# A graph network's convolution stage: the next group's centring, transpose and product stand ahead of the node pass

**Trace summary.** One profiled execution on the slowest core, in us unless ns is written; L12 is line 12 of the kernel. 1 busy time (PEld: TensorE's weight loads), 2 busy tenths in 40 slices (PEclk: granted clock), 3 DMA queues, 4 the chain that ended last, 5 costly groups with the idle time before them and its releaser, 6 DMA issues. The chain is left out here.

```text
span 4833.3 us, 35304 instructions
## 1 busy us (share of the span) xinstructions
PE 2080.2 (43%) x7610; PEld 1471.9 (30%) x7610; DVE 3361.1 (70%) x9509; ACT 1204.3 (25%) x2584; POOL 3559.6 (74%) x3174
## 2 busy tenths in 40 slices
PE   4066666631222221224666676444444343333330
PEld 2033333321111111112444444344433233333320
DVE  7188888754555556556777777588888587777775
ACT  2033333311222222221222222222222222222222
POOL 7777777755777777776777777677777677777765
PEclk9588777865555555556666666655555555555555
DMA  7522232333333333332333333356555355455548
GB/s 281 224 65 89 82 91 79 91 122 88 101 92 100 95 98 102 91 86 62 66 63 62 65 66 65 69 141 141 138 132 131 84 138 109 105 121 117 112 93 336
DMA packets 396081, 530.44 MB, mean 110 GB/s; under 512 B 248681, under 2 KB 281498, under 8 KB 381146
## 3 DMA queue, kind: packets, MB, share of 16 engines
q0 software_dynamic: 166208, 97.04, 15.4%
q1 hardware_dynamic: 102458, 228.53, 14.5%
q10 hardware_dynamic: 127200, 202.61, 12.4%
HBM read 337.20 MB, written 190.72 MB: 109 GB/s over the span
## 5 line engine op out<-in xcount | busy, mean ns | idle before, releaser
L1270 POOL DMA_INDIRECT sums<-e_part,sum_at x392 | 621.4, 1585 | 182.9 <-issue 111.9
L1248 PE MATMUL e_psV<-e_V,e_same 128*128 128x33 f32 x1176 | 310.6, 354 | 336.0 <-ACT e_part L1994 294.8
L1404 PE MATMUL e_psB<-e_WB,e_hT 128*128 128x512 f32 x392 | 323.8, 922 | 241.9 <-DVE e_prod L1468 241.9
L288 PE MATMUL e_psT<-ident,e_h 128*128 128x128 f32 x294 | 100.5, 406 | 715.1 <-ACT e_h L1830 311.9
L1248 PEld LDWEIGHTS e_psV<-e_V,e_same 128*128 128x128 f32 x1176 | 269.8, 280 | 402.5 <-issue 291.3
L1250 PE MATMUL e_psV<-e_V,e_cross 128*128 128x33 f32 x1764 | 386.3, 354 | 0.0
L288 PE MATMUL e_psT<-ident,H 128*128 128x128 f32 x98 | 33.8, 448 | 773.9 <-ACT H L281 773.9
L1270 POOL DMA_INDIRECT square_sums<-e_part,square_at x196 | 309.1, 1577 | 72.0 <-issue 58.6
L1250 PEld LDWEIGHTS e_psV<-e_V,e_cross 128*128 128x128 f32 x1764 | 353.4, 279 | 0.0
L605 PE MATMUL e_psX<-e_WB,e_hT 128*128 128x425 f32 x392 | 251.5, 733 | 138.4 <-DVE e_prod L745 115.1
L913 POOL DMA_INDIRECT maxes<-e_new,max_at x196 | 223.5, 1140 | 93.6 <-issue 66.0
(11 more groups left out here) (312 smaller groups left out, 7886.9 us busy)
## 6 DMA issues: line engine op xcount, KB each, us to landing
H<-softmax ACTq DMA_DIRECT2D x33, 1632.0 KB, 8.1
softmax<-H ACTq DMA_DIRECT2D x1, 53312.0 KB, 146.3
e_nA<-maxes ACTq DMA_DIRECT2D x33, 1584.0 KB, 9.1
maxes<-zeros SPq DMA_DIRECT2D x49, 1056.0 KB, 6.0
sums<-zeros SPq DMA_DIRECT2D x49, 528.0 KB
e_keys<-keyT_src SPq DMA_DIRECT2D x98, 256.0 KB, 3.5
e_keys<-keyT_dst SPq DMA_DIRECT2D x98, 256.0 KB, 3.6
d_S<-square_sums SPq DMA_DIRECT2D x17, 792.0 KB, 9.1
```

What stands on the lines that cost most here:

```text
L288: last = self.nc.tensor.transpose(psT[:, n, :], rows.rearrange("p a f -> p (a f)"), self.M.ident[:, :])
L1248: last = nc.tensor.matmul(psV[:, j, :], same[:, j, :], V[:, j, 0:width], start=True, stop=j == G - 1)
L1270: nc.gpsimd.indirect_dma_start(out=sums, out_offset=rows_at(at, G * g + j), in_=part[g % 2][:, j, :], in_offset=None, compute_op=ALU.add). ...
L1404: nc.tensor.matmul(psB[j % 2][:, :, :].rearrange("p f b -> p (f b)"), hT[:, 0, :], WB2[:, j, :, :].rearrange("p f b -> p (f b)"), start=Tr ...
```

**Timings so far.**

| | before |
|---|---|
| device time, median of 3 | 4838.95 us (4832.16 to 4841.31) |
| profiled execution | 4835.07 us, span 4833.3 us |
| VectorE busy, share of the span | 3361.1 us, 70% |
| GpSimd busy | 3559.6 us, 74% |
| TensorE busy | 2080.2 us, 43% |
| ScalarE busy | 1204.3 us, 25% |
| 3100 to 3800 us: VectorE / GpSimd / TensorE / ScalarE busy | 582.8 / 508.4 / 319.1 / 183.3 us of 700 |
| 3100 to 3800 us: granted TensorE clock | 0.53 |

**Computes.**

```python
def gcn_conv(X, edge_index, W, b, n):
    src, dst = (edge_index[0], edge_index[1])
    loops = jnp.arange(n)
    row = jnp.concatenate([dst, loops])
    col = jnp.concatenate([src, loops])
    deg = jax.ops.segment_sum(jnp.ones(row.shape, X.dtype), row, num_segments=n)
    dinv = jax.lax.rsqrt(jnp.maximum(deg, 1.0))
    h = X @ W
    msg = h[col] * (dinv[col] * dinv[row])[:, None]
    return jax.ops.segment_sum(msg, row, num_segments=n) + b
...
h = jax.nn.relu(gcn_conv(X, edge_index, W, b, n))
e = jnp.abs(h[src] - h[dst]) ** P
s = jax.ops.segment_sum(e, src, num_segments=n)
...
return jnp.tanh(mean)
```

**Modification.** The part of a group that takes its gathered rows up to the product with the weight is now a function `rows`. On VectorE, `rows(g + 1)` (add, sum, centre) stands behind group g's last multiply and ahead of the node step. On TensorE, `rows(g + 1)` (transpose, product) stands behind the sums of group g and ahead of the node step. On ScalarE, `rows(g + 1)` (square, relu, copy of the transposed rows) stands behind the root of group g. Behind it comes the copy of the sums of group g itself, where before it was the sums of group g - 1 that were copied at this place, then `nodes.sync` and the node step. `part` has three buffers in this stage instead of two.

```diff
@@ -1267,7 +1267,7 @@
         pool.wait_ge(part_ready, g + 1)
         pool.nop(nofuse=True)
         for j in range(G):
-            nc.gpsimd.indirect_dma_start(out=sums, out_offset=rows_at(at, G * g + j), in_=part[g % 2][:, j, :],
+            nc.gpsimd.indirect_dma_start(out=sums, out_offset=rows_at(at, G * g + j), in_=part[g % len(part)][:, j, :],
                                          in_offset=None, compute_op=ALU.add).then_inc(landed, 16)
 
     for g in range(depth):
@@ -1784,7 +1784,7 @@
         same = [sb(f"same{u}", [P, G, P]) for u in range(2)]
         cross = [sb(f"cross{u}", [P, len(CROSSED), P]) for u in range(2)]
         V = [sb(f"V{u}", [P, G, W]) for u in range(2)]
-        part = [sb(f"part{u}", [P, G, W]) for u in range(2)]
+        part = [sb(f"part{u}", [P, G, W]) for u in range(D)]
         psT = ps("psT", [P, 1, P])
         psR = ps("psR", [P, G, F])
         psV = ps("psV", [P, G, W])
@@ -1821,49 +1821,50 @@
 
         @block.scalar
         def _(act):
-            def front(g, u, i):
+            def rows(g, u, i):
                 act.wait_ge(x_in[u], 16 * G * (i + 1))
                 wait(act, V_ready, g)
                 nc.scalar.activation(droot[:, :], R[u][:, :, F], ACT.Sqrt, bias=M.ones[:, 0:1]).then_inc(droot_ready, 1)
                 act.wait_ge(norm.centred, g + 1)
                 nc.scalar.activation(norm.sq[:, :, :], norm.diff[:, :, :], ACT.Square).then_inc(norm.squared, 1)
                 nc.scalar.activation(norm.h[:, :, :], norm.diff[:, :, :], ACT.Relu, scale=LN_GAIN).then_inc(norm.h_ready, 1)
-                norm.take_root(act, g)
                 act.wait_ge(hT_psum, g + 1)
                 nc.scalar.activation(hT[:, :], psT[:, 0, :], ACT.Copy).then_inc(hT_ready, 1)
 
             def body(g, u, i):
-                if live(g):
-                    front(g, u, i)
-                if live(g - 1):
-                    act.wait_ge(sums_ready, g)
-                    wait(act, landed, 16 * G * (g - 2))
-                    copy_out(act, g - 1)
+                norm.take_root(act, g)
+                if live(g + 1):
+                    rows(g + 1, (g + 1) % 3, (g + 1) // 3)
+                act.wait_ge(sums_ready, g + 1)
+                wait(act, landed, 16 * G * (g - 2))
+                nc.scalar.activation(part_of(part, g), psV[:, :, :], ACT.Copy).then_inc(part_ready, 1)
                 if g:
                     nodes.sync(act, (g - 1) // 3, (g - 1) % 3)
                 nodes.scalar(act, i, u)
 
-            def copy_out(act, g):
-                nc.scalar.activation(part_of(part, g), psV[:, :, :], ACT.Copy).then_inc(part_ready, 1)
-
             nodes.sync(act, 0, 0)
-            for g in range(NG + 1):
+            rows(0, 0, 0)
+            for g in range(NG):
                 body(g, g % 3, g // 3)
 
         @block.tensor
         def _(pe):
+            def rows(g):
+                norm.transpose(pe, psT, g, hT_psum)
+                pe.wait_ge(hT_ready, g + 1)
+                wait(pe, V_ready, g)
+                nc.tensor.matmul(psR[:, :, :].rearrange("p a f -> p (a f)"), hT[:, :], M.W3B[:, :],
+                                 start=True, stop=True).then_inc(psR_ready, 1)
+
             def body(g, u, i):
-                if live(g):
-                    norm.transpose(pe, psT, g, hT_psum)
-                    pe.wait_ge(hT_ready, g + 1)
-                    wait(pe, V_ready, g)
-                    nc.tensor.matmul(psR[:, :, :].rearrange("p a f -> p (a f)"), hT[:, :], M.W3B[:, :],
-                                     start=True, stop=True).then_inc(psR_ready, 1)
-                    pe.wait_ge(V_ready, g + 1)
-                    wait(pe, part_ready, g)
-                    sum_equal(nc, psV, same[g % 2], cross[g % 2], V[g % 2], W).then_inc(sums_ready, 1)
+                pe.wait_ge(V_ready, g + 1)
+                wait(pe, part_ready, g)
+                sum_equal(nc, psV, same[g % 2], cross[g % 2], V[g % 2], W).then_inc(sums_ready, 1)
+                if live(g + 1):
+                    rows(g + 1)
                 nodes.tensor(pe, i, u)
 
+            rows(0)
             for g in range(NG):
                 body(g, g % 3, g // 3)
 
@@ -1872,12 +1873,14 @@
             s = Steps(dve, s_dve, 0)
             sn = Steps(dve, nodes.steps, 0)
 
-            def body(g, u, i):
+            def rows(g, u, i):
                 dve.wait_ge(x_in[u], 16 * G * (i + 1))
                 x = M.X[:, 0, cols(g), :]
                 s.done(nc.vector.scalar_tensor_tensor(x, R[u][:, :, 0:F], 0.0, x, ALU.max, ALU.add))
                 s.sync()
                 norm.centre(s, x)
+
+            def body(g, u, i):
                 dve.wait_ge(keys_in[u], 16 * (i + 1))
                 wait(dve, sums_ready, g - 1)
                 equal_keys(nc, nodes.key, g, keys[:, u, :, :], same[g % 2], cross[g % 2]).then_inc(keys_free, 1)
@@ -1908,7 +1914,7 @@
 
 
 def part_of(part, g):
-    return part[g % 2][:, :, :]
+    return part[g % len(part)][:, :, :]
 
 
 def square_edges(nc, t, M):
```

**Outcome.** Run time went up by 0.9%.

| | before | after |
|---|---|---|
| device time, median of 4 | 4836.74 us (4832.16 to 4841.31) | 4880.28 us (4878.51 to 4881.05) |
| ratio | | 1.009, 95% interval 1.0075 to 1.0106 |
| span of the profiled execution | 4833.3 us | 4876.8 us |
| VectorE busy | 3361.1 us | 3371.1 us |

The account below looks back on a forecast made before the run. The prediction took VectorE to bound the convolution stage: minus 57 us of product wait and 112 us of added node-pass waits gave +55 us, shaded slightly to a forecast of 4885 us, range 4850 to 4912.

Parts of the forecast that it names:

- VectorE sets the time of the stage: Convolution stage: VectorE bounds it, busy for 583 of 700 us, with GpSimd close behind.
- The wait for the product: VectorE's wait for the product with the weight, convolution stage: 56.7 us over 49 groups, nearly all removed, minus 57 us.
- The fade would be late: First node step: exponential ready 8.3 us behind the multiply, wanted after 3.5 us; VectorE waits 4.8 us in each of 16 chunks.
- The root of the third node step: Third node step: root comes at about 7.0 us, wanted after 4.8 us with the centring; 2.2 us more wait.
- The sum of the terms: Whole kernel: 112 us of added node-pass waits against minus 57 us gives +55 us, shaded slightly for overlapping issues.
- The node loads: Node pass: loads are issued about 5 us later and just arrive in time.
- The strongest way to the other side: Convolution stage: ScalarE's delay hides behind VectorE's work; GpSimd and landings cap the gain near 25 us, 4814 us; faster: 0.16.

**Why the prediction was right.**

The main cause of the measured outcome: the kernel became 43.5 us slower (4836.74 to 4880.28 us) because ScalarE, which runs its instructions in order, now reaches its part of the node pass only behind the 20 sum matmuls of the group. VectorE, the engine that sets the time of this stage, waits for it there, 74.0 us for the exponential (the fade) and 24.0 us for the root over 16 chunks of nodes. That is more than the 56.7 us wait for the product with the weight that the change removed. With only the exponential, square and relu of the node step moved ahead of that wait, the kernel took 4822.97 us, 57 us less.

- VectorE sets the time of the stage, said the prediction, although GpSimd has more busy time in the whole span. Right. The change in VectorE's waits gives the time within 3 us in all five changed kernels: +45.0 us for the change (measured +43.5); +113.8 us with the copy of the sums in their own step alone (+114.4); -9.3 us for the change with the exponential, square and relu ahead (-11.9); +42.2 us for the change with the copy one group later (+45.1); -24.1 us with that copy later and, on TensorE, the next transpose and product ahead of the sums (-24.1).
- The wait for the product, 57 us, would go. Right: 56.7 us before, none after. It is gone in all four kernels that make the next group's product ahead, and stands at 57.7 us in the one that only moves the copy.
- The fade would be late by 4.8 us in each chunk, 77 us in all. Right: 74.0 us, 4.6 us a chunk. It was to be ready 8.3 us behind the group's last multiply and wanted after 3.5 us; the terms listed for it (sums, transpose and its copy, copy of the sums, DMA issues, table load, exponential) add up to 8.1 us. The trace has 8.0 us, and VectorE wants it after 3.4 us.
- The root of the third node step would cost 2.2 us a chunk. The direction was right, but the term was too large: 24.0 / 16 = 1.5 us. The prediction put the root's end 7.0 us behind the multiply, as if copies and DMA issues followed one another. The trace has it 6.15 us behind (3333.78 - 3327.63): the issues start with the copy of the sums, and the root starts 0.83 us behind that copy's start (start us, us):

```profile
3332.64 0.28 ACT L1840 ACTIVATE e_part<-e_psV 128x132 f32<-128x132 f32 x1
...
3333.47 0.31 ACT L1750 ACTIVATE e_n_root<-e_n_ssq,ln_eps 128x24 f32<-128x24 f32 x1 [0.56 <-issue]
```

- The sum of the terms was +55 us, shaded by some 9 us because issues may overlap; the measured balance of waits is +45.0 us. The overlap is real, but the 9 us was not worked out. That 4885 us came within 5 us of 4880.28 us is in part luck.
- One term was missed: 3.4 us, 0.2 us a chunk, by which the first key comparison of a group now waits for the last node instruction of VectorE itself. Before, the centring stood between them.
- The node loads, issued about 5 us later, would still arrive in time. Right: no wait of VectorE for them shows in the stage. It was close: one load was issued at 3332.97 us and VectorE read that tile from 3342.72 us, 9.7 us later. Such loads took a median 7.0 us here, against 9.5 us before the change.
- The strongest way to the other side was that ScalarE's delay is hidden, with GpSimd and the landings of its adds capping the gain near 25 us. The delay was not hidden. With the copy of the sums one group later and the next transpose and product ahead of the sums on TensorE, the kernel took 4810.74 us, a gain of 24.1 us. That this is near the cap does not show a cap: GpSimd waited 7.2 us for landings there (47.4 us before), and VectorE's waits alone add up to the gain. No run tests how far GpSimd would let the time fall.

What each part does: with the copy of the sums in the same step alone, the kernel took 4949.24 us. With the whole change it took 4880.28 us, and with the whole change but the copy one group later 4879.92 us. So the work moved ahead wins its 56.7 us and loses more, 72.6 + 22.6 = 95.2 us, through its own wait for the transposed rows, and the copy adds almost nothing to that delay once it is there.

The Trainium skill, in "PSUM — Partial Sum Buffer", section "Engine vs sequencer instructions", says that the queues of ScalarE and VectorE are strictly first in, first out. The traces agree: in one chunk of the changed kernel the exponential's input was ready at 3298.46 us, yet its table load starts at 3303.46 us, behind the copy of the sums at 3302.02 us.

**What to carry to other kernels.**

When work is moved ahead on one engine, look at which instruction of the other in-order engines now stands in front of what the limiting engine waits for next; a wait put ahead of a short, urgent instruction costs whatever exceeds the limiting engine's slack. Here the exponential came 8.0 us behind the multiply, 3.4 us were free, and 4.6 us were lost in each chunk. Put work for the next turn (transpose, product) ahead of the long job of this turn (sums) on the producer, too, or its consumers inherit the long job: that order was worth 69 us here (4879.92 to 4810.74 us). And when two waits hide each other, undoing one of them shows nothing: only removing both, or passing both, tells what they cost.

**What the runs showed of the hardware.**

Switching the activation table on ScalarE took 1.31 us. In the kernel with the exponential, square and relu moved ahead (4822.97 us) the load follows the relu directly and the exponential follows the load (timeline of that kernel, start us, us):

```profile
3327.18 0.29 ACT L1835 ACTIVATE e_h<-e_diff 128x128 f32<-128x128 f32 x1
...
3327.49 1.28 ACT L1732 ACT_TABLE_LOAD   x1
...
3328.78 0.28 ACT L1732 ACTIVATE e_n_fade<-e_n_gaps 128x96 f32<-128x96 f32 x1
```

From the end of the relu at 3327.47 to the start of the exponential at 3328.78 it is 1.31 us, and 1.31 to 1.32 us in all 16 chunks. The Trainium skill, in "ScalarE: Activation LUTs", section "What ACT_TABLE_LOAD costs", gives 1283 ns for the load, which agrees with the 1.28 us here, and another 1380 ns of drain, 2.66 us in all for a switch. This trace has no room for such a drain, and the measurement decides.

The length of the sums goes with TensorE's clock. In the changed kernel, by stretches (us, length, then PE, PEld, DVE, ACT, POOL busy, the granted clock, DMA share, GB/s):

```profile
3311.30:3314.20 2.90, 2.90 (x23) 2.82 (x21) 2.90 (x7) 0.51 (x2) 1.94 (x2) 0.81 0.69 134
3297.00:3301.60 4.60, 4.53 (x21) 4.45 (x21) 3.25 (x9) 0.81 (x3) 2.94 (x3) 0.50 0.39 64
3307.00:3311.50 4.50, 3.95 (x20) 3.58 (x18) 4.08 (x15) 2.64 (x7) 3.05 (x3) 0.50 1.19 262
3292.00:3297.00 5.00, 0.00 (x0) 0.00 (x0) 4.40 (x15) 0.30 (x1) 4.33 (x3) 0.50 0.80 209
```

The sums in the first stretch took 2.8 us at a mean granted clock of 0.81, behind the node matmuls that kept TensorE busy for 3.95 of 4.5 us. The same sums in the second stretch took 4.5 us at 0.50, which is the 1.2 GHz level, behind 5.0 us without a matmul. That is the case in which VectorE waits for the fade, and all 33 groups without node matmuls just ahead took 4.5 us at 0.50 too. The 16 groups behind node matmuls were not alike. TensorE was busy for 3.75 to 3.95 us of the 4.5 us before each of them, yet eight had sums of 4.3 us at 0.50 and the other eight 2.3 to 2.8 us at 0.81 to 1.00. So what TensorE did just before does not settle the clock, and why it rose for some groups only stays open.
